# A selective state-space layer with a 16-expert layer behind it: the dense tail replaced by token tiles and sorted blocks of 256 rows

### What does this kernel compute?

```python
def _L0_attn_ref(x, ...):
    x_and_res = x @ W_in
    xi, res = jnp.split(x_and_res, 2, axis=-1)      # 2 x 2048 channels
    xi = silu(causal_conv4(xi) + conv_b)
    Bm, Cm = jnp.split(xi @ W_xproj, 2, axis=-1)    # 16 states
    delta = jax.nn.softplus(xi @ W_dt + b_dt)
    # per token: h = h * exp(delta * A) + delta * B * u ; y = sum(h * C)
    ...
    y = (y + xi * D_param) * _silu(res)
    return y @ W_out

def _L0_ffn_ref(u, centroids, expert_biases, Wr, br, Ws, bs):
    TOP_K = 2
    raw_scores = jnp.einsum('bsd,ed->bse', u, centroids)
    s = jax.nn.softmax(raw_scores + expert_biases, axis=-1)
    topk_vals, topk_idx = jax.lax.top_k(s, TOP_K)
    g_topk = jnp.sum(jax.nn.one_hot(topk_idx, N_r, dtype=s.dtype) * topk_vals[..., None], axis=-2)
    xe = jnp.einsum('bsd,eod->bseo', u, Wr) + br
    routed = jnp.einsum('bse,bseo->bso', g_topk, xe)
    shared = (jnp.einsum('bsd,eod->bso', u, Ws) + jnp.sum(bs, axis=0)) / N_s
    return u + routed + shared

x = _layernorm(x + _L0_attn_ref(x, ...), axis=-1)
x = _layernorm(x + _L0_ffn_ref(x, ...), axis=-1)
```

### What was edited?

The whole tail is written anew, with tokens on the partitions. While the front runs, GpSimd's queue also starts 128 transfers that copy the 16 experts' weights from f32 to a bf16 tensor in DRAM. The first part of the tail takes 16 tiles of 128 tokens: projection, layer norm, scores, the two best experts, the shared experts' sum (their two matrices are added first), and each token's place in its two experts' lists, which an indirect transfer writes to DRAM. The second part runs 31 blocks of 256 list entries: the block's expert weights and tokens are gathered by index, transposed, multiplied and stored as f32 rows. Indices out of bounds (experts of unused blocks, empty list entries) are skipped by the gathers; the products and stores of such blocks are still made. The third part gathers each token's two result rows, weights and adds them, and does the last layer norm. The front's code is otherwise as it was.

```diff
+NTT = TH // 128
+TCAP = NTT * 128
+NBLK = (2 * TCAP + 16 * 255) // 256
+NJ = 2 * TCAP // 256
...
+                if k >= 0 and s % 4 == 2:
+                    r = (k * 8 + s // 4) * 16
+                    ge.dma_start(
+                        out=Wr_bf[r:r + 16].rearrange("r (a c) -> (r a) c", a=8),
+                        in_=Wr_f[r:r + 16].rearrange("r (a c) -> (r a) c", a=8),
+                    ).then_inc(s_cast, 16)
...
+    def sp_tail1(sy):
...
+        for q in range(8):
+            if q >= 2:
+                sy.wait_ge(t_wsum, q - 1)
+            sy.dma_start(out=tl[f"wsa{q % 2}"][:], in_=Ws_f[0][:, q * D:(q + 1) * D]).then_inc(t_ws[q % 2], 16)
+            sy.dma_start(out=tl[f"wsb{q % 2}"][:], in_=Ws_f[1][:, q * D:(q + 1) * D]).then_inc(t_ws[q % 2], 16)
...
+        for i in range(NTT):
+            if i + 2 < NTT:
+                load_x1(i + 2)
+            if i % 2 == 1 and (i + 3) // 2 < NTT // 2:
+                load_g((i + 3) // 2)
+            sy.wait_ge(t_xb, i + 1)
+            sy.dma_start(out=x1_hbm[i * 128:(i + 1) * 128],
+                         in_=tl[f"x1b{i % 2}"][:]).then_inc(t_x1[i % 2], 16)
+
+    def pool_tail1(ge):
+        for q in range(4):
+            w = slice(q * 4 * D, (q + 1) * 4 * D)
+            ge.dma_start(out=tl["wout"][:, w], in_=W_out[:, w]).then_inc(t_wo[q], 16)
+        ge.dma_start(out=tl["cent"][:], in_=centT).then_inc(t_ce, 16)
+        ge.wait_ge(t_lc, 80)
+        ge.wait_ge(t_idz, 16)
+        for i in range(NTT):
+            ge.wait_ge(t_ps, i + 1)
+            for s in range(2):
+                ge.indirect_dma_start(
+                    out=ids_hbm.rearrange("a (c o) -> (a c) o", o=1),
+                    out_offset=bass.IndirectOffsetOnAxis(
+                        ap=tl["posi"][:, 2 * i + s:2 * i + s + 1], axis=0),
+                    in_=tl["tokid"][:, i:i + 1], in_offset=None).then_inc(t_sc, 16)
+
+    def pe_tail1(te):
+        for i in range(NTT + 2):
+            if i < NTT:
+                if i >= 2:
+                    te.wait_ge(t_r, i - 1)
+                te.wait_ge(t_g[(i // 2) % 2], 16 * (i // 4 + 1))
+                gch = tl[f"gch{(i // 2) % 2}"]
+                for ct in range(CT):
+                    if i == 0 and ct % 4 == 0:
+                        te.wait_ge(t_wo[ct // 4], 16)
+                    te.matmul(pb[2 * (i % 2)], gch[:, ct * TA + (i % 2) * 128:ct * TA + (i % 2) * 128 + 128],
+                              tl["wout"][:, ct * D:ct * D + 512], start=(ct == 0), stop=(ct == CT - 1))
+            if 1 <= i <= NTT:
+                te.wait_ge(t_xb, i)
+                if i >= 2:
+                    te.wait_ge(t_xt, i - 1)
+                else:
+                    te.wait_ge(t_cc, 2)
+                    te.wait_ge(t_ce, 16)
+                for q in range(DT):
+                    mm = te.transpose(pb[4].bitcast(BF16)[:, q * 128:(q + 1) * 128],
+                                      tl[f"x1b{(i - 1) % 2}"][:, q * 128:(q + 1) * 128], tl["idb"][:])
+                mm.then_inc(t_tr, 1)
...
+                    te.matmul(pb[5][:, 16:32], tl["trib"][:], tl["msel"][:, j * NST:(j + 1) * NST],
+                              start=True, stop=False)
+                    te.matmul(pb[5][:, 16:32], tl["oneb"][:], tl["macc"][:, j * NST:(j + 1) * NST],
+                              start=False, stop=True)
+                    mm = te.transpose(pb[5][0:18, 128:256], tl["gx"][:, (j % 2) * 18:(j % 2) * 18 + 18],
+                                      sid128[:])
...
+                for n in range(2):
+                    for q in range(DT):
+                        te.matmul(pb[6 + n], tl[f"x1T{j % 3}"][:, q * 128:(q + 1) * 128],
+                                  tl["wsum"][:, q * D + n * 512:q * D + (n + 1) * 512],
+                                  start=(q == 0), stop=False)
+                te.wait_ge(t_r5, i)
+                for n in range(2):
+                    mm = te.matmul(pb[6 + n], tl["gts"][:, (j % 2) * 128:(j % 2) * 128 + 128],
+                                   tl["rbias"][:, n * 512:(n + 1) * 512], start=False, stop=True)
+                mm.then_inc(t_sh, 1)
...
+    def dve_tail1(ve):
...
+        for q in range(8):
+            sum_ws(q)
...
+                ve.tensor_tensor(tl[f"r{c}"][:], PP[:, c * 1024:(c + 1) * 1024], tl[f"xt{i % 3}"][:],
+                                 ALU.add).then_inc(t_r, 1)
+                ve.wait_ge(t_r, i + 1)
+                ve.bn_stats(tl["stat"][:, 12 * c:12 * c + 6], tl[f"r{c}"][:, 0:512]).then_inc(t_v, 1)
+                ve.bn_stats(tl["stat"][:, 12 * c + 6:12 * c + 12], tl[f"r{c}"][:, 512:1024]).then_inc(t_v, 1)
...
+                ve.tensor_reduce(mm[:, 0:1], lg, AX.X, ALU.max).then_inc(t_v, 1)
+                v += 1
...
+                acc = tl["acc"][:, j * D:(j + 1) * D]
+                ve.scalar_tensor_tensor(out=acc, in0=PP[:, 3072:4096], scalar=0.5, in1=acc,
+                                        op0=ALU.mult, op1=ALU.add).then_inc(t_ac, 1)
...
+        ve.tensor_tensor(cb3, br_(incl, NBLK, NST), bc(bidx, NBLK, NST), ALU.is_le).then_inc(t_v, 1)
...
+        ve.tensor_reduce(e_, cb3, AX.X, ALU.add).then_inc(t_v, 1)
...
+        ve.tensor_scalar(w_, e_, 128.0, None, ALU.mult).then_inc(t_v, 1)
...
+        ve.tensor_scalar(tl["widx"][:], w_, pcol, None, ALU.add).then_inc(t_v, 1)
...
+    def pool_blocks(ge):
+        wmax = ge.snap(ge.to_reg(NEXP * 128 - 1))
+        xmax = ge.snap(ge.to_reg(TCAP - 1))
...
+        ids(0)
+        ids(1)
+        for b in range(NBLK):
+            if b >= 3:
+                ge.wait_ge(t_bm, 2 * (b - 2))
+            ge.indirect_dma_start(
+                out=tl[f"we{b % 3}"][:], out_offset=None, in_=Wr_bf,
+                in_offset=bass.IndirectOffsetOnAxis(ap=tl["widx"][:, b:b + 1], axis=0),
+                bounds_check=wmax, oob_is_err=False,
+            ).then_inc(t_w[b % 3], 16)
+            ge.wait_ge(t_id[b % 4], 16 * (b // 4 + 1))
+            if b < 3:
+                ge.wait_ge(t_xz, b + 1)
+            for s in range(2):
+                ge.indirect_dma_start(
+                    out=tl[f"xg{b % 3}"][:, s * D:(s + 1) * D], out_offset=None, in_=x1_hbm,
+                    in_offset=bass.IndirectOffsetOnAxis(ap=tl[f"idt{b % 4}"][:, s:s + 1], axis=0),
+                    bounds_check=xmax, oob_is_err=False,
+                ).then_inc(t_xg[b % 3], 16)
+            if b + 2 < NBLK:
+                ids(b + 2)
+        ge.wait_ge(t_tab, 2)
+        for i in range(3):
+            ge.wait_ge(t_ys[i], 16 * ((NBLK - i + 2) // 3))
+        for i in range(NTT):
+            if i >= 3:
+                ge.wait_ge(t_cb, i - 2)
+            for s in range(2):
+                ge.indirect_dma_start(
+                    out=tl[f"ys{i % 3}"][:, s * D:(s + 1) * D], out_offset=None, in_=y_hbm,
+                    in_offset=bass.IndirectOffsetOnAxis(ap=tl["yrow"][:, 2 * i + s:2 * i + s + 1], axis=0),
+                ).then_inc(t_yg[i % 3], 16)
+
+    def pe_blocks(te):
...
+        tr(0)
+        for n in range(NSUB):
+            b = n // 2
+            if n + 1 < NSUB:
+                tr(n + 1)
+            te.wait_ge(t_bx, n + 1)
+            te.wait_ge(t_w[b % 3], 16 * (b // 3 + 1))
+            if n >= 3:
+                te.wait_ge(t_be, n - 2)
+            for h in range(2):
+                for q in range(DT):
+                    mm = te.matmul(pb[PAIR[n % 3] + h], tl[f"bT{n % 3}"][:, q * 128:(q + 1) * 128],
+                                   tl[f"we{b % 3}"][:, q * D + h * 512:q * D + (h + 1) * 512],
+                                   start=(q == 0), stop=(q == DT - 1))
+            mm.then_inc(t_bm, 1)
...
+    def dve_blocks(ve, v):
+        for i in range(2):
+            ve.wait_ge(t_x1[i], 16 * (NTT // 2))
+        for i in range(3):
+            ve.memset(tl[f"xg{i}"][:], 0.0).then_inc(t_xz, 1)
+        for n in range(NSUB):
+            b, s = n // 2, n % 2
+            ve.wait_ge(t_bm, n + 1)
+            if s == 0 and b >= 3:
+                ve.wait_ge(t_ys[b % 3], 16 * (b // 3))
+            p0 = PAIR[n % 3] * 512
+            ve.tensor_copy(tl[f"ys{b % 3}"][:, s * D:(s + 1) * D], PP[:, p0:p0 + 1024]).then_inc(t_be, 1)
...
+                ve.scalar_tensor_tensor(out=acc, in0=tl[f"ys{i % 3}"][:, 0:D], scalar=tl["gate"][:, 2 * i:2 * i + 1],
+                                        in1=acc, op0=ALU.mult, op1=ALU.add).then_inc(t_v, 1)
+                v += 1
+                ve.wait_ge(t_v, v)
+                ve.scalar_tensor_tensor(out=acc, in0=tl[f"ys{i % 3}"][:, D:2 * D],
+                                        scalar=tl["gate"][:, 2 * i + 1:2 * i + 2],
+                                        in1=acc, op0=ALU.mult, op1=ALU.add).then_inc(t_cb, 1)
+                ve.wait_ge(t_cb, i + 1)
+                ve.bn_stats(tl["stat"][:, 12 * c:12 * c + 6], acc[:, 0:512]).then_inc(t_v, 1)
...
+    def sp_blocks(sy):
+        for b in range(NBLK):
+            sy.wait_ge(t_be, 2 * b + 2)
```

(285 more changed lines are left out.)

743 lines of the change are left out of this document (325 added, 418 removed).

### Where does the old version spend its time?

One profiled execution on the slowest core, in us unless ns is written; L12 is line 12 of the kernel. 1 busy time (PEld: TensorE's weight loads), 2 busy tenths in 40 slices (PEclk: granted clock), 3 DMA queues, 4 the chain that ended last, 5 costly groups with the idle time before them and its releaser, 6 DMA issues.

```text
span 6688.0 us, 50461 instructions; the slowest of 8 cores (6655.7 to 6688.0 us)
## 1 busy us (share of the span) xinstructions
PE 3792.1 (57%) x16000; PEld 1961.5 (29%) x16000; DVE 4728.3 (71%) x1911; ACT 1793.9 (27%) x2483; POOL 318.2 (5%) x544
## 2 busy tenths in 40 slices
PE   4424333332336666666666666654563848759486
PEld 3212222221223333333333333322121313323132
DVE  2999999999999999999999999995323222132222
ACT  2444444443443333333333333321000000000000
POOL 1000000000000000000000000000000000000000
PEclk8656666665667888888888888876776979879798
DMA  7535534453455544464545455423104857758484
GB/s 127 90 66 91 91 72 85 83 87 74 86 99 80 93 82 92 87 94 81 98 82 97 84 92 88 76 42 84 55 34 96 140 109 128 132 101 138 95 144 89
DMA packets 286596, 612.43 MB, mean 92 GB/s; under 512 B 22592, under 2 KB 138304, under 8 KB 265360
## 3 DMA queue, kind: packets, MB, share of 16 engines
q0 software_dynamic: 159312, 432.24, 38.4%
q1 hardware_dynamic: 127024, 176.97, 12.1%
HBM read 990.49 MB, written 34.21 MB: 153 GB/s over the span
## 4 chain that ended last, share of the span: by engine, by line
DVE 53%; DMA 16%; PE 14%; issue 13%; ACT 3%; DVEq 1%; SPq 0%; ACTq 0%; POOL 0%; POOLq 0%
DVE h L631 30%; DVE dBu L623 15%; DMA wr<-WrT 11%; PE PP L1037 5%; PE PP L862 2%; PE PP L436 2%; PE PP L418 1%; DMA gbc_b<-gbc_b 1%; DVE u_b L128 1%; DVE stat L128 1%; DMA wr<-WsT 1%; PE PP L731 1%; DVE du L614 1%; DVE ym L641 1%; PE PP L736 1%
## 5 line engine op out<-in xcount | busy, mean ns | idle before, releaser
L631 DVE TENSOR_TENSOR_SCAN h<-dA,dBu 128x2056 f32<-128x2056 f32 x512 | 2274.2, 4442 | 251.5 <-DVE dBu L623 143.0
L436 PE MATMUL PP<-ym,sid 128*128 128x512 f32 x2048 | 1255.3, 770 | 905.3 <-DVE ym L641 905.1
L623 DVE TENSOR_TENSOR dBu<-du,bcl 128x2048 f32<-128x2048 f32 x512 | 1171.8, 2289 | 31.1 <-DVE du L614 5.4
L1037 PE MATMUL PP<-ue,wr 128*128 128x512 bf16 x4096 | 935.8, 392 | 210.3 <-DVE ue L128 112.1
L524 ACT ACTIVATE dA<-d,negA 128x2048 f32<-128x2048 f32 x512 | 1020.3, 1993 | 1.6 <-issue 0.3
L436 PEld LDWEIGHTS PP<-ym,sid 128*128 128x128 f32 x2048 | 486.3, 249 | 1552.1 <-issue 1551.5
L418 PE MATMUL PP<-xib,wdt 128*128 128x256 bf16 x4096 | 546.2, 300 | 230.2 <-DMA wdt<-W_dtx 230.2
L399 PE MATMUL PP<-xiraw,wcv 128*128 128x256 bf16 x1024 | 185.6, 341 | 815.0 <-ACT xiraw L455 815.0
L1037 PEld LDWEIGHTS PP<-ue,wr 128*128 128x128 bf16 x4096 | 407.8, 100 | 739.9 <-issue 298.8
L641 DVE TENSOR_TENSOR ym<-h,bcl 128x2048 f32<-128x2048 f32 x256 | 586.9, 2293 | 45.1 <-DVE h L631 43.3
L418 PEld LDWEIGHTS PP<-xib,wdt 128*128 128x128 bf16 x4096 | 435.3, 107 | 361.4 <-issue 276.0
(11 more groups left out here) (102 smaller groups left out, 1879.8 us busy)
## 6 DMA issues: line engine op xcount, KB each, us to landing
wdt<-W_dtx POOLq DMA_DIRECT2D x128, 1024.0 KB, 12.2
wr<-WrT POOLq DMA_DIRECT2D x64, 2048.0 KB, 15.2
wx<-W_inx POOLq DMA_DIRECT2D x192, 512.0 KB, 10.6
bcl<-bc_hbm SPq DMA_DIRECT2D x256, 256.0 KB, 6.2
wcv<-convd POOLq DMA_DIRECT2D x128, 256.0 KB, 6.5
bcl<-bc_hbm SPq DMA_DIRECT2D x256, 128.0 KB, 4.2
wr<-WsT POOLq DMA_DIRECT2D x8, 2048.0 KB, 14.9
xb<-xT POOLq DMA_DIRECT2D x16, 512.0 KB, 20.9
```

Source lines behind the costliest of these rows:

```text
L436: mm = te.matmul(pb[zb], sid128[:], ym[r % 2][:, zb * 512:(zb + 1) * 512], start=(n == 0), stop=(n == NST - 1))
L623: ve.tensor_tensor(dBu3[:, :, 1:TAp], du3, bview, ALU.mult).then_inc(s_dbu, 1)
L631: ve.tensor_tensor_scan(out=h_b[:], data0=dA_b[st % 2][:], data1=dBu[:], initial=0.0, op0=ALU.mult, op1=ALU.add).then_inc(s_scan, 1)
L1037: cT.inc(te.matmul(pb[banks_d[dt_i]][:, 0:TC], wr_b[wi_][:, kt * D + dt_i * 128: kt * D + (dt_i + 1) * 128], mov[:, kt * TC:(kt + 1) * TC] ...
```

### How fast was the old version?

| | us |
|---|---|
| time of the kernel, median of three | 6687.85 (6684.61 to 6744.01) |
| span of the profiled execution, slowest core | 6688.0 (cores 6655.7 to 6688.0) |
| PE busy over the span | 3792.1 (57%) |
| DVE busy over the span | 4728.3 (71%) |
| ACT busy over the span | 1793.9 (27%) |
| DVE busy from 4500 to 4600 us | 90.82 |
| DVE busy from 4600 to 4700 us | 11.69 |

### What was predicted before the run?

The prediction took the kernel's end to be bound by dense expert work, after a front limited by VectorE's scans. Front 4,600 us, late weight loads 60 and new tail 940 sum to 5,600 us, range 5,420 to 5,850.

### Faster or slower?

New time over old: 0.8097, so faster.

The changed kernel takes 5436.89 us (median of four, 5433.8 to 5440.91) beside 6715.93 us (6684.61 to 6756.47) of the kernel before: a ratio of 0.8097, 95% interval 0.8054 to 0.8141. The profiled execution has a span of 5435.2 us. Five further kernels and one cut from the old one were run on the chip; where their whole times are given, those of the kernel before on the same chip stand beside them, and the other readings are lengths of stages inside one trace. In the run with the weights gathered once, the cores of one die were granted a lower clock than the others (0.72 beside 0.76), so its stage is read from the other die's cores.

The account below looks back on a forecast made before the run.

Parts of the forecast that it names:

- the front would be delayed by the weight copies: Front: casting weights writes 32 MB, 190 us of engine time; 60 us added for late weight loads.
- Prologue: Start of the new tail: loading 8 MB of shared weights and W_out, 70 us.
- Tiles: Tail's 16 tiles of token work: matmuls 11 and 4 us, VectorE about 11 us; together 19 us each, 304 us.
- Tables and first gathers: Tail, between the token tiles and the blocks: 20 us.
- Blocks: Tail's 31 expert blocks, bound by transfers: 24 filled at 14 us and 7 at 9 us, 400 us.
- the price per MB: Block transfers: 5.9 us per written MB with f32 sources, up to 20 us a filled block; 14 taken with bf16.
- Last stage: End of the tail: the final 16 tiles at 9 us each, 145 us.
- The rival: Tail: 188 indirect gathers or scatters, serial at 15 us, 2,820 us, ending near 7,900 us; slower by over 1% 0.03.

### Why was the prediction right, and where its sum was not?

The time fell from 6,716 to 5,437 us mainly because the tail computes 2 of 16 routed experts per token instead of all 16. In the kernel before, the tail went from about 4,608 us to 6,684 us; in the changed one it goes from 4,605 to 5,435 us. One run shows the cause. With only two routed experts left in the old tail a chunk of 512 tokens took 175 to 184 us and not 405 us, 15.8 to 16.3 us for each expert left out, which is 890 to 910 us for the 56 visits that fell away; the whole kernel got about 940 us faster. That is some 70% of the gain of 1,279 us. A second run shows that the number of blocks sets the new stage: with the new kernel's 31 blocks run twice it grew by 345 us, 11 us a block.

The new form of the expert products is not what is fast. A filled block of 256 list entries takes 11.1 us (median of the cores; 11.8 on the slowest), where the old form took 8 us for the same work (15.8 to 16.3 us for 512 tokens). All 16 experts for every token would be 128 filled blocks, by estimate 128 x 11.8 = 1,510 us, beside 64 x 16 = 1,020 us in the old form. The gain comes from there being so few blocks.

The other 30%, 340 to 390 us, is the form of the tail. It is what is left over, and no run took it apart; the stages give an estimate. The old tail had 474 us of projection and gating, four times 111 to 120 us per chunk for reloading, gate rows and a layer norm chain, and 8 visits of shared experts at 16 us, 1,050 to 1,080 us in all. The new one does the first part, shared experts and lists included, in 391 us and the last in 108 us, 499 us in all, some 560 to 580 us less. Against that, its blocks take 330 us where 8 visits of routed experts in the old form would take about 130 us, 200 us more.

What the prediction had right is the mechanism: removed products as the gain, and transfers, not TensorE, as the pace of a filled block. Its terms, one by one:

- That the front would be delayed by the weight copies, by 60 us: wrong, nothing that shows. VectorE's busy time from 500 to 2,230 us stayed at 1,614 us, and the front ended 3 us earlier on the same core. Weight loads did land later with the copies (14.4 us and not 12.2), and DMA was busier (0.56 and not 0.48). But TensorE waited for such loads 185 us from 500 to 2,230 us, beside 180 us before, and VectorE was busy for 93% of that stretch with or without the copies.
- Prologue 70 us: measured 72 us. Right.
- Tiles 19 us each, 304 us: measured 274 us, but not made of what was forecast, so that it came out near is luck. TensorE alone takes 13.2 us a tile, about 210 us, and VectorE fits behind it. The rest is transfers that stall, which the prediction had nothing for: once the scatters of token numbers run, loads of 512 KB take up to 48 us, and from 4,740 to 4,900 us only 71 GB/s are moved with the DMA engines counted as full. With the scatters held back until the last tile the same loads landed in 4.1 us and the tiles took 225 us. The 32 scatters of 128 entries of 4 bytes then took 168 to 205 us to land, up to 6.4 us each. Left among the tiles they cost some 50 us; held back they were all waited for, and the kernel got slower (5,578 us). The Trainium skill, DMA: Bandwidth & Descriptors, section Specifications, says that below 512 B a transfer is done as read-modify-write and is off line rate. The scatters' slowness (128 entries of 4 bytes in up to 6.4 us) fits it, but no run here varied the entry size.
- Tables and first gathers 20 us: measured 45 us on the slowest core. The term left out that the gathers must wait for the last scatters; 24 us of it is that landing.
- Blocks 24 x 14 + 7 x 9 = 400 us: measured 330 us, about 22 x 11.8 us filled and 9 unused at 7.8 us. That transfers bound the filled ones was right: with half of the matmuls left out a filled block still took 10.7 us at 315 GB/s, 0.3 to 0.7 us less than on the same core before, and with the weights gathered only once every block took TensorE's 7.7 us. The size was off because the price per MB (4 us, 14 us for 3.5 MB) was derived from loads with f32 sources, and 3.5 MB in 11.8 us is 3.4 us per MB. The same page and section of the Trainium skill gives an HBM limit of about 358 GB/s per core; the 291 to 315 GB/s of these stages are 81 to 88% of it, at a DMA share of 0.85 to 0.95.
- Last stage 145 us: measured 108 us. Its tiles come every 5.6 us and not every 9, with some 20 us at the start and the end.
- The rival, that each of the 188 indirect transfers costs 15 us one after the other, did not come true. A gather did take 13 us to land, but 83 indirect transfers were issued in the 253 us of filled blocks, one every 3 us, so they overlap. Only the 4-byte scatters have something of it, at up to 6.4 us each.

The bounds on the gathers are worth 99 us of the block stage: with every block and empty entry gathered it took 413 us and not 314 us (median of the cores), and the kernel 5,567 us.

So the sum came out 163 us or 3% high: 55 us for the front (it ended at 4,605 us and not at 4,660), 70 us for the blocks, 37 us for the last stage and 30 us for the tiles too much, against 25 us too little for the tables. The measured time lies only 17 us above the lower end of the stated range, 5,420 us. Without the stall of some 50 us among the tiles, which the prediction did not know of, it would by this estimate lie below the range; that the number held is in part luck.

### What carries over to other kernels?

Price a sparse rewrite by the work that is left and ask what paces each piece of it: here 31 blocks replaced 64 visits of routed experts, and the pace of the filled ones is set by transfers, so that skipping unused gathers was worth 99 us while halving the matmuls was worth 26 us. Take the price of a transfer from one with the same source type and row length. Look for tiny scattered writes in a DMA budget: here 32 of them carried 16 KB and under 2% of their queue's time, and the loads beside them took ten times as long.

### What did the runs show of the hardware?

- Scatters of 128 entries of 4 bytes to DRAM, 32 issued one after the other on each of the 8 cores, took 168 to 205 us to land, 5.2 to 6.4 us each, with nothing beside them and a DMA share of 0.03. While such scatters ran, loads of 512 KB landed in a median of 39.5 us instead of 4.1 us. The scatters' own queue was counted as busy for 0.7% and 1.6% of those stretches.
- 64 MB of f32 copied to bf16 within DRAM, in 128 pieces that land in 15.7 us each, cost a front in which VectorE is 93% busy nothing that can be measured.
- Gathers of whole rows by index (16 KB rows of weights, 2 KB rows of tokens) ran at 291 to 315 GB/s together with the stores, and one costs GpSimd 1.0 us to issue. When nine blocks in a row and all empty entries gathered the same rows, the stretch of those nine blocks ran at 224 GB/s with a DMA share of 0.86 (core 0).
